# A block of attention, experts, autocorrelation and quantised MLP: slot arithmetic on GpSimd, gate shift on ScalarE, kept masks instead of a running count, a new opening order

## What was changed

The slot arithmetic (`slot`, `over`, `slots`) moves from VectorE to GpSimd, with one more cast. The negated maximum for the gate's exponential is made on ScalarE. The masks of all 16 tiles are kept, and the count of earlier tokens, so far a running sum on VectorE, is taken on TensorE by one ones-matrix product for each earlier tile. In the opening 14 matmuls of ones by ones run on TensorE before its first data, the values go to DRAM and back in two halves of 4 batches, and the order of a few steps on TensorE, ScalarE, VectorE and GpSimd is another.

```diff
--- before.py
+++ after.py
...
@@ -30,6 +30,8 @@
 TAIL = I - (IK - 1) * P
 NB = 512
 TOPK = 5
+HV = 4
+WARM = 14
 EPS = 1e-5
 QMAX = 127.0
 MAGIC = 1.5 * 2.0 ** 23
...
@@ -228,9 +230,7 @@
         topi = sb("topi", [P, 2, 8], U32)
         eidx = sb("eidx", [P, 2, 2])
         ntop = sb("ntop", [P, 2])
-        mask = sb("mask", [P, 2, 2, E], BF16)
-        seen = sb("seen", [P, 2, E], BF16)
-        seen1 = sb("seen1", [P, E])
+        mask = sb("mask", [P, NT, E], BF16)
         gexp = sb("gexp", [P, 2, E])
         gsum = sb("gsum", [P, NT])
         lm = sb("lm", [P, 2, E])
...
@@ -283,7 +283,7 @@
 
         ps = ctx.enter_context(nc.psum_tensor("ps", [P, 8, 512], F32))
 
-        vdram = nc.dram_tensor("values_by_head", [HB, TCP, NH * B * DH], F32, kind="Internal").ap()
+        vdram = nc.dram_tensor("values_by_head", [HB, TCP, 2, NH * HV * DH], F32, kind="Internal").ap()
         disp = nc.dram_tensor("dispatched", [SLOTS, ROW], F32, kind="Internal").ap()
         ytok = nc.dram_tensor("expert_rows_by_token", [B * TQ, D], F32, kind="Internal").ap()
 
...
@@ -318,7 +318,8 @@
         eAV, pWO, x1s = stage("attended_copied", 1), stage("ao_projected", 1), stage("x1", 1)
         ln2, rs2, ap2 = stage("ln2_statistics", 4), stage("ln2_rstd", 4), stage("ln2", 2)
         pX2, eX2, pLG = stage("x2_transposed", 1), stage("x2T_copied", 1), stage("router_logits", 1)
-        ga, gx, pLOC, sl = stage("chosen", 9), stage("gate_exp", 2), stage("positions", 1), stage("slots_known", 6)
+        ga, gx, pLOC, sl = stage("chosen", 6), stage("gate_exp", 3), stage("positions", 1), stage("positions_known", 2)
+        pl = stage("slots_known", 5)
         bulk = sem("gates_and_slots")
 
         pD, eD = stage("dsp_transposed", 1), stage("dspT_copied", 1)
...
@@ -405,12 +406,16 @@
             sp.dma_start(x[:, 6:NT, :], xv[:, 6:NT, :]).then_inc(ld["x2"], 16)
             sp.dma_start(b1[:], a["b1"]).then_inc(ld["b1"], 16)
             sp.wait_ge(consts.sem, ZEROS)
-            sp.dma_start(vdram[:, TC:TCP].rearrange("h k n -> h (k n)"), zeros[0:HB, 0:2, 0:NH * B * DH // 2]).then_inc(vpad, 16)
-            sp.wait_ge(eV, B)
-            sp.dma_start(vdram[:, 0:TC].rearrange("h k n -> k h n"), v0s.rearrange("k h p b d -> k h (p b d)")).then_inc(vst, 16)
-            sp.wait_ge(vpad, 16)
-            sp.wait_ge(vst, 16)
-            sp.dma_start(vpk[0:KR].rearrange("p c g b d -> p c (g b d)"), vdram.rearrange("h (k c) n -> (h k) c n", c=KC)).then_inc(vld, 16)
+            sp.dma_start(vdram[:, TC:TCP].rearrange("h k i n -> h (k i n)"), zeros[0:HB, 0:2, 0:NH * B * DH // 2]).then_inc(vpad, 16)
+            vkeys = vdram.rearrange("h (k c) i n -> (h k) c i n", c=KC)
+            for i in range(2):
+                sp.wait_ge(eV, HV * (i + 1))
+                if i:
+                    sp.wait_ge(vld, 16 * i)
+                sp.dma_start(vdram[:, 0:TC, i].rearrange("h k n -> k h n"), v0s[:, :, i].rearrange("k h g b d -> k h (g b d)")).then_inc(vst, 16)
+                sp.wait_ge(vpad, 16)
+                sp.wait_ge(vst, 16 * (i + 1))
+                sp.dma_start(vpk[0:KR, i].rearrange("p c g b d -> p c (g b d)"), vkeys[:, :, i]).then_inc(vld, 16)
             sp.wait_ge(idset, 1)
             for e in range(SLOTS // (P * 4)):
                 sp.dma_start(disp.rearrange("(e p t) d -> e p t d", p=P, t=4)[e], zeros[:]).then_inc(zeroed, 16)
...
@@ -537,8 +541,9 @@
             def values(r):
                 if r.shift(-2).valid:
                     gp.wait_ge(pAV.sem, pAV.at(r.shift(-2)))
+                gp.wait_ge(vld, 16 * (r.n // HV + 1))
                 for c in range(KC):
-                    ins = gp.tensor_tensor(vblk[0:KR, r.parity, c::KC], vpk[0:KR, c, :, r.n, None, :].broadcast_to([KR, NH, HB, DH]),
+                    ins = gp.tensor_tensor(vblk[0:KR, r.parity, c::KC], vpk[0:KR, r.n // HV, c, :, r.n % HV, None, :].broadcast_to([KR, NH, HB, DH]),
                                            keyrows[0:KR, None, :, None].broadcast_to([KR, NH, HB, DH]), ALU.mult)
                 ins.then_inc(vb.sem, 1)
 
...
@@ -554,7 +559,17 @@
                         gp.wait_ge(scat[r.parity][t], 16 * r.half)
                 gp.tensor_copy(xn2id[:, r.parity], ids[:, bass.ds(r.n * 2, 2)]).then_inc(idset, 1)
                 gp.wait_ge(idset, r.n + 2)
+                at = bass.ds(r.n * 2, 2)
                 gp.wait_ge(sl.sem, sl.at(r))
+                gp.tensor_tensor(slot[:], eidx[:, r.parity], pos[:, at], ALU.add).then_inc(pl.sem, 1)
+                gp.tensor_scalar(over[:], pos[:, at], 1.0 - CAP, 0.0, ALU.add, ALU.max).then_inc(pl.sem, 1)
+                gp.wait_ge(pl.sem, pl.at(r, 2))
+                gp.tensor_tensor(over[:], over[:], farc[:], ALU.mult).then_inc(pl.sem, 1)
+                gp.wait_ge(pl.sem, pl.at(r, 3))
+                gp.tensor_tensor(slot[:], slot[:], over[:], ALU.add).then_inc(pl.sem, 1)
+                gp.wait_ge(pl.sem, pl.at(r, 4))
+                gp.tensor_copy(slots[:, r.parity], slot[:]).then_inc(pl.sem, 1)
+                gp.wait_ge(pl.sem, pl.at(r))
                 alone(gp)
                 for t in range(2):
                     gp.indirect_dma_start(out=disp, out_offset=bass.IndirectOffsetOnAxis(ap=slots[:, r.parity, t:t + 1], axis=0),
...
@@ -590,17 +605,18 @@
             def body(r):
                 if r.shift(2).valid:
                     keys(r.shift(2))
+                if r.n < 2:
+                    scales1(3 + r.n)
                 if r.n == 0:
-                    gp.wait_ge(vld, 16)
                     values(r)
-                if r.shift(1).valid:
+                elif r.shift(1).valid:
                     values(r.shift(1))
                 if r.shift(-3).valid:
                     scatter(r.shift(-3))
-                if r.n < 2:
-                    scales1(3 + r.n)
                 if r.shift(1).valid:
                     normalise(r.shift(1), 0)
+                if r.n == 0:
+                    values(r.shift(1))
                 if r.shift(-1).valid:
                     scales_of(r.shift(-1), ln2, rs2, ap2, mv2, vare2, rstd2, nmean2, nmr2)
                 if r.shift(1).valid:
...
@@ -854,13 +870,12 @@
 
                 pe.wait_ge(ga.sem, ga.at(r))
                 pe.wait_ge(gx.sem, gx.at(r))
-                for t in range(2):
-                    o = ps[:, 7, t * E:(t + 1) * E]
-                    pe.matmul(o, onesb[:], seen[:, r.parity], start=True, stop=False)
-                    if t:
-                        pe.matmul(o, onesb[:], mask[:, r.parity, 0], start=False, stop=False)
-                    ins = pe.matmul(o, trib[:], mask[:, r.parity, t], start=False, stop=True)
-                ins.then_inc(pLOC.sem, 1)
+                lo = ps[:, 7, 0:2 * E].rearrange("p (t e) -> p t e", t=2)
+                m = mask[:, 2 * r.n:2 * r.n + 2]
+                pe.matmul(lo, trib[:], m, start=True, stop=False)
+                for n in range(2 * r.n):
+                    pe.matmul(lo, onesb[:], mask[:, n, None, :].broadcast_to([P, 2, E]), start=False, stop=False)
+                pe.matmul(lo[:, 1], onesb[:], m[:, 0], start=False, stop=True).then_inc(pLOC.sem, 1)
 
             def body(r):
                 b, n, n2, p, pp, p3 = r, r.shift(1), r.shift(2), r.shift(-1), r.shift(-2), r.shift(-3)
...
@@ -900,6 +915,9 @@
                     attend(b)
 
             first, second = Round(0, 0, B), Round(0, 1, B)
+            pe.wait_ge(consts.sem, ONES)
+            for n in range(WARM):
+                pe.matmul(ps[:, 0, 0:P], onesf[:], onesf[:], start=True, stop=True)
             pe.wait_ge(ld["ctxT"], 16)
             pe.wait_ge(ld["w0k"], 16)
             k0(0, 0)
...
@@ -916,9 +934,9 @@
             pe.wait_ge(ek0.sem, 2)
             v0(0)
             turn_in(second)
+            scores(first, 1)
             pe.wait_ge(ek0.sem, 3)
             v0(1)
-            scores(first, 1)
             proj(second)
             pe.wait_ge(ek0.sem, 4)
             v0(2)
...
@@ -1174,7 +1192,7 @@
             def copy_v0(g):
                 act.wait_ge(pV, g + 1)
                 for b in (2 * g, 2 * g + 1):
-                    act.copy(v0s[:, :, :, b], ps[0:TC, V_BANK[g], (b % 2) * D:(b % 2 + 1) * D].rearrange("k (g h d) -> k h g d", h=HB, d=DH)).then_inc(eV, 1)
+                    act.copy(v0s[:, :, b // HV, :, b % HV], ps[0:TC, V_BANK[g], (b % 2) * D:(b % 2 + 1) * D].rearrange("k (g h d) -> k h g d", h=HB, d=DH)).then_inc(eV, 1)
 
             def probs(r, t):
                 act.wait_ge(ms.sem, ms.at(r, 2 * t + 2))
...
@@ -1233,7 +1251,10 @@
                 act.copy(x2T[:].rearrange("p t k s -> p (t k s)"), ps[:, 7, :]).then_inc(eX2.sem, 1)
 
             def gate(r):
-                act.wait_ge(ga.sem, ga.at(r, 5))
+                act.wait_ge(ga.sem, ga.at(r, 2))
+                act.mul(ntop[:], top[:, :, 0], -1.0).then_inc(gx.sem, 1)
+                act.wait_ge(gx.sem, gx.at(r, 1))
+                act.wait_ge(ga.sem, ga.at(r, 4))
                 for t in range(2):
```

(77 more changed lines are left out.)

## What the kernel has to compute

```python
x = x + tanh(g_xattn[0]) * xattn(layernorm(x), ctx)      # softmax(q k^T / 4) v, then Wo
# router, on the layernormed x
idx = argmax(softmax(x @ wg))
mask1 = one_hot(idx, E)
locations1 = cumsum(mask1, axis=0) - 1.0                 # place of a token in its expert's queue
mask1 = mask1 * (locations1 < C)                         # tokens over the capacity are dropped
dispatched = einsum('sec,sm->ecm', dispatch_mask, x)
```

## The kernel as it stood

| what | value |
|---|---|
| median of 3 runs | 473.54 us (471.19 to 476.48) |
| profiled execution, own time | 468.05 us |
| its span in the trace | 466.3 us |
| mean granted TensorE clock | 0.936 |
| busy, share of the span | PE 86%, DVE 58%, ACT 44%, POOL 45% |
| attention and router | from the start to about 161 us of the span |
| granted clock, 0 to 30, 30 to 40, 40 to 50 us | 1.00, 0.72, 0.94 |

### Profiler output for the unedited kernel

The page is one execution under the profiler, slowest core; times in us unless marked ns, Lnnn a source line. Parts: engine busy times, 40 slices in busy tenths (PEclk is TensorE's granted clock), DMA queues, the critical chain, the costliest instruction groups (busy, mean ns, idle before and its releaser), DMA issues.

```text
span 466.3 us, 6471 instructions
## 1 busy us (share of the span) xinstructions
PE 402.1 (86%) x2126; PEld 305.3 (65%) x2128; DVE 268.5 (58%) x560; ACT 206.4 (44%) x382; POOL 211.3 (45%) x317
## 2 busy tenths in 40 slices
PE   4976999999978399999999999799996997488365
PEld 3655778788766258888888887477754886232132
DVE  1375789999994535430111002469585897379794
ACT  3453566766663215122222120645421255698461
POOL 4446586687665211211111003257592674173063
PEclk9997999999999759999999999899997999599697
DMA  7229990000001025657555121500000000000013
GB/s 248 82 64 304 403 372 26 24 25 11 13 25 46 20 80 174 200 189 237 187 194 177 39 113 43 181 2 0 1 1 0 1 0 1 0 1 1 1 67 112
DMA packets 20121, 42.72 MB, mean 92 GB/s; under 512 B 2375, under 2 KB 14498, under 8 KB 17916
## 3 DMA queue, kind: packets, MB, share of 16 engines
q1 hardware_dynamic: 18204, 37.06, 23.6%
q0 software_dynamic: 1888, 5.30, 3.2%
HBM read 31.56 MB, written 11.14 MB: 92 GB/s over the span
## 4 chain that ended last, share of the span: by engine, by line
PE 53%; DVE 19%; issue 10%; POOL 9%; ACT 5%; DMA 3%; SPq 0%; POOLq 0%; DVEq 0%; ACTq 0%
PE ps L714 42%; PE ps L747 3%; POOL wbuf L649 3%; PE ps L784 2%; POOL rstd L525 2%; DVE den L1484 2%; PE ps L810 2%; DMA pool<-values_by_head 1%; DVE pool L1475 1%; DVE wbuf L1712 1%; DVE wbuf L1851 1%; DVE hmaxs L1807 1%; POOL wbuf L669 1%; DMA w0b<-in_w 1%; PE ps L944 1%
## 5 line engine op out<-in xcount | busy, mean ns | idle before, releaser
L714 PE MATMUL ps<-dspT,wbuf 128*128 128x256 f32 x256 | 57.9, 385 | 0.0
L1309 ACT ACTIVATE pool<-ps,b 128x256 f32<-128x256 f32 x64 | 26.7, 470 | 70.5 <-PE ps L714 70.5
L714 PE MATMUL ps<-wbuf,pool 128*128 128x256 f32 x256 | 56.4, 379 | 0.0
L1655 DVE TENSOR_TENSOR pool<-ps,b 128x512 f32<-128x512 f32 x8 | 5.5, 691 | 85.4 <-PE ps L714 85.4
L714 PEld LDWEIGHTS ps<-dspT,wbuf 128*128 128x128 f32 x256 | 49.0, 194 | 6.9 <-issue 0.3
L624 POOL DMA_INDIRECT expert_rows_by_token<-pool,eids x16 | 15.7, 981 | 83.2 <-DVE pool L1655 80.8
L714 PEld LDWEIGHTS ps<-wbuf,pool 128*128 128x128 f32 x256 | 48.6, 190 | 6.6
L548 POOL TENSOR_TENSOR pool<-pool,rden 128x1232 f32<-128x1232 f32 x16 | 36.0, 2247 | 27.7 <-DVE rden L1491 27.7
L1212 ACT ACTIVATE xn<-x,nmr,rstd 128x256 f32<-128x256 f32 (+1 forms) x48 | 26.2, 594 | 23.1 <-POOL nmr L527 22.8
L1194 ACT COPY pool<-ps 104x512 f32<-104x512 f32 x48 | 26.4, 583 | 20.6 <-PE ps L810 20.6
L784 PE MATMUL ps<-pool 64*128 64x154 f32 (+1 forms) x192 | 27.2, 382 | 4.8 <-DVE pool L1478 4.1
(11 more groups left out here) (228 smaller groups left out, 850.5 us busy)
## 6 DMA issues: line engine op xcount, KB each, us to landing
wbuf<-in_w SPq DMA_DIRECT2D x16, 1024.0 KB, 4.9
dispatched<-pool SPq DMA_DIRECT2D x4, 514.0 KB, 9.9
dsp<-dispatched SPq DMA_DIRECT2D x8, 257.0 KB, 5.7
expert_rows_by_token<-pool SPq DMA_DIRECT2D x4, 512.0 KB, 13.7
pool<-expert_rows_by_token SPq DMA_DIRECT2D x8, 256.0 KB, 4.6
out<-x SPq DMA_DIRECT2D x8, 256.0 KB, 2.2
x<-in_x SPq DMA_DIRECT2D x1, 1280.0 KB, 9.2
w0b<-in_w SPq DMA_DIRECT2D x4, 256.0 KB, 7.2
```

The costliest lines, as they stand in the source:

```text
L714: return pe.matmul(o, l, r, start=(k == 0), stop=(k == n - 1))
L1309: act.activation(hid[:, r.parity, f], ps[:, 2 + f // 2, (f % 2) * CAP:(f % 2 + 1) * CAP], ACT.Gelu_apprx_tanh, bias=b1[:, bass.ds(r.n * FK ...
```

## A guess before measuring

It took TensorE as the opening's bound, the values' store and load as round 0's, and VectorE as the middle rounds'. Savings of 1.5 + 4.5 + 2 + 1 = 9 us from 473.54 gave 464.5 us, range 459.5 to 469.5.

## Measured

Faster: a run takes 3.0% less time than it did.

The kernel after takes 458.04 us (median of 4, 456.78 to 458.78), the kernel before beside it 473.93 us (471.19 to 476.48). The ratio is 0.970, with a 95% interval of 0.965 to 0.975: 12 to 16 us less.

A forecast was written before the change was run, and what follows sets the result against it.

The forecast's parts named there:

- The values: Round 0, waiting on values stored and loaded: in halves the first pair starts some 5 us earlier; 4.5 us off counted.
- Run-in of TensorE: Opening: after dummy matmuls the first eight products take about 2.4 us in place of 4.37; 1.5 us off counted.
- Middle rounds: Four rounds to 135.24 us, 14.65 each, hung on VectorE; relieved, TensorE sets them: 0.5 us each, 2 us off.
- Draining rounds: Last rounds of attention: shorter choice saves about 1 us, longer way to the last slots gives part back; 1 us counted.
- everything behind the router: Stages after the router: they follow in sequence and move with the earlier gain, with no term of their own.
- The feared other side: Middle rounds: GpSimd's list becomes longest, each round grows to 15.5 us, the values' gain is eaten, giving 475 us.

The follow-up runs named there:

- the router part alone: The kernel before with only slots on GpSimd, shift on ScalarE and kept masks summed on TensorE, nothing of the opening: 472.41 us, ratio 0.979-1.001.

## Looking back

### Why the prediction was right in its direction and short in its size

I predicted 464.5 us (459.5 to 469.5), 9 us less, as a sum of four terms. The kernel took 458.04, so the direction was right and the largest term was the main cause; the gain, 15.9 us, was larger than forecast by more than half, and the time lies 1.5 us below the range. Two things are in this. The traced executions differ by 10.0 us, near the forecast 9, but in part by luck: the opening gave 8.3 us where the sum had 6.0, the middle 2.8 where it had 2, and the rest took 1.2 us back where the sum had a gain of 1. The other 4 to 6 us lie in executions of the kernel before at a lower clock than its traced one.

**Main cause.** The change took a stall of TensorE out of the first round. Round 0 attends with values that had gone to DRAM and back (10 us), after which GpSimd made the value products of two batches (3.5 us) and the scales of later batches (2.0 us), and ScalarE a normalised input and a copy, before TensorE could go on. The change starts the trip 6.5 us earlier and also takes the value products of one batch out of that chain. With both undone the kernel took 468.75 us in place of 458.04. With only the halves undone it took 461.1, with only the order undone 458.6: either one covers most of the same stall.

**The values: predicted 4.5 us, measured 7.0 at the attending product and 9.6 in the whole span. This step failed, by its size.** I saw that GpSimd's scales would stand in the way and set off half of the trip for them. But they were in the way before as well, behind the load; now they overlap it. The attending product of round 0 came 7.0 us earlier by the two together.

The sum also put the new order of the first softmax at nothing. In the kernel before TensorE ended its work ahead of attending at 42.87 us and attended at 46.46, so earlier values alone could have brought 3.6 us, or 4.9 together with the run-in's 1.3; this is an estimate from these rows. The 8.3 us were there because that work ended at 37.29 in the kernel after. The order brings next to nothing while the stall stands: with the stall put back and this order kept, the attending product came only 1.3 us before that of the kernel before, which is the run-in's share. No run put the old order of the softmax back alone, so its share of the 8.3 us is read from the traces and not tested.

The rest of the 9.6 us is the clock, which the sum left out: with both undone TensorE waited 8.02 us and then ran 24 products in 5.39 us in place of 2.81. The Trainium skill ("TensorE: Matmul & The Clock Gate", section "HAM oscillation — how this bites in real kernels") describes just that, a wait for a DMA after which the array starts over at half rate. The trace agrees: granted clock 0.54 from 40 to 50 us with the stall, 1.00 without. In the trace of the kernel before the half clock fell on the products ahead of the long wait instead (0.61 from 35 to 43 us), where it cost nothing, since 3.58 us of waiting followed them.

**Run-in of TensorE: predicted 1.5 us, about right in the opening.** The first eight products took 2.31 us in place of 4.37, and 0.8 us were lost because the weights landed later in that execution. Without the run-in the attending product came 1.44 us later, and the median rose by 0.8 us, which is not clear of the spread.

**Middle rounds: predicted 2 us, 0.5 in each of four; measured 2.9 in these rounds and 3.2 to 4.2 at equal clock with the router part alone. The size was near, the place was wrong.** I divided the time of four rounds by four, 14.65 us each, and took VectorE for the limit of each. But the first two took 14.16 and 14.15 us, TensorE's own pace, and gained less than 0.1 us each; the third took 14.63 and gained 0.5. The other 2.4 us come from the last stretch up to the positions, 15.7 us before and 13.4 after: it has no next batch to transpose and project, so TensorE had less to do than VectorE and waited 2.8 us for it. There VectorE and ScalarE are the limit still (0.43 us). The added mask products are 16 columns wide, not 8, and cost 0.025 us each. GpSimd stayed within its round, as I said. VectorE's relief was smaller than the removed instructions: the next instruction with two SBUF inputs now waits for GpSimd's normalisation (1418 ns in place of 160), which cost TensorE nothing here.

**Draining rounds: predicted 1 us, measured -0.3.** From the position products of round 7 to the first product behind the attention stage 28.0 us passed, 27.7 before. The last choice did get shorter, but the clock had fallen by then: 0.50 in the last 7 us of the stage against 0.60, and the router's last eight products took 1.89 us in place of 1.28. Nor did everything behind the router simply move with it: those stages took 0.85 us longer.

**The feared other side,** that GpSimd's longer list becomes the limit, did not come: its idle time ahead of the normalisations fell from 12.3 us in nine to 2.7 in eight, but not to nothing.

Between the 10.0 us of the two spans and the 14 to 16 of the medians lie executions of the kernel before at a lower clock than its traced one. Two traces of it, both at 0.936, did not show where that clock is lost. The kernel with only the router's part changed shows one candidate: in an execution at 0.906 the half clock fell on the 24 attending products of round 0, behind the stall, which took 5.39 us in place of 2.81. That the kernel before loses time there in its usual executions is not shown. This part of the gain is measured, not explained.

### What to carry to other kernels

When a buffer makes a round trip ahead of its first use, write down everything that stands between its landing and the consumer on each in-order engine: work that needs only other data can go ahead of the wait, and that may be worth as much as an earlier start of the trip. Price a stall of TensorE at its length plus the products behind it at half clock (8.0 us and 2.6 us here), and look when each engine would be ready for the same step, since the gain ends where the next wait begins. Do not divide the time of several rounds by their number: read the wait in each, as one of them may hold nearly all of it. If two edits cover the same stall, test them singly and together, or each will look worthless.

### What the runs showed of the hardware

- TensorE began at half rate although the clock row says 1.00 for the first 20 us: eight product records of 128x308 took 4.37 us, and 2.31 us behind 4.9 us of dummy products.
- The run-in may also steady the clock later on. The four kernels with it spread over 0.8 to 2.1 us (one of them over ten executions), the three without it over 4.9 to 11 us. Only one pair, with and without run-in (2.0 and 4.9 us, four executions each), differs in nothing else, so this is a hint.
- A VectorE instruction on 128x2 with two SBUF inputs took from 160 to 2077 ns; the long ones (0.8 to 2.1 us) ran while GpSimd's 2.25 us product was under way and ended within 0.04 us of it. The reductions from PSUM of 128x924 stayed at 1.1 us.
- The same kernel at a mean granted clock of 0.936 and of 0.906 took 468 to 469 and 476 to 479 us.
